# Shared down products in banks of their own, and a routed gather list made one block later

## The edit

The last four tiles' shared down products get accumulators in other banks, and their waits for earlier adds go or change. The second shared down product moves behind the last shared up product. The first group's weights are made in block 0. The second group's places, list and tokens are each made one block later, and ScalarE's token columns and GpSimd's gathers of blocks 5 to 18 follow by one block.

```diff
-        sd_ps = [bankQ[:, 1, 0:D], y_acc]
+        sd_ps = [bankQ[:, 1, 0:D], y_acc, bankQ[:, 1, 0:D], y_acc,
+                 bankQ[:, 0, 0:D], bankR[:, 0, 0:D], bankQ[:, 1, 0:D], y_acc]
...
                 pe.wait_ge(s_lo, JS * (hf + 1))
-                wait(pe, xf_ok, n - 1)
+                if n in (2, 3):
+                    pe.wait_ge(xf_ok, n - 1)
+                if n == 4:
+                    pe.wait_ge(s_gate, 2 * JS)
+                if n in (6, 7):
+                    pe.wait_ge(xf_ok, n - 3)
...
             shared_down(0)
-            shared_down(1)
             token_table(0)
             shared_up(3, 0)
             shared_up(3, 1)
+            shared_down(1)
             shared_down(2)
             shared_down(3)
             e = [expert_of(0)]
             shared_down(4)
             shared_down(5)
+            turn_block(0)
             shared_down(6)
-            turn_block(0)
             shared_down(7)
...
-                if i == 2:
+                if i == 3:
                     token_table(1)
... ScalarE
             shared_silu(2)
+            shared_split(2)
             c = [tokens_of(0)]
-            shared_split(2)
...
-            raise_e(1)
             split_block(0)
...
+                if i > 2 and i + FIRST - 2 - (i == 3) < NBLK:
+                    c.append(tokens_of(i + FIRST - 2 - (i == 3)))
+                silu_block(i)
                 if i == 0:
+                    raise_e(1)
                     act.activation(warm[:, :], mhalf[:, 0:1], ACT.Silu)
-                if i > 1 and i + FIRST - 1 - (i == 2) < NBLK:
-                    c.append(tokens_of(i + FIRST - 1 - (i == 2)))
-                silu_block(i)
                 if i > 0:
                     out_block(i - 1, c[i - 1])
-                if i == 2:
+                if i == 3:
                     c.append(tokens_of(FIRST + 1))
... VectorE
-            list_first()
             shared_gate(2)
             read_logits(7)
+            list_first()
             read_tokens(0)
+            shared_split(2)
             add_shared(0)
-            shared_split(2)
+            shared_gate(3)
             add_shared(1)
-            below_largest(1)
-            shared_gate(3)
+            shared_split(3)
             add_shared(2)
-            shared_split(3)
             add_shared(3)
             add_shared(4)
-            weigh(0)
+            split_block(0)
             add_shared(5)
-            split_block(0)
             add_shared(6)
             add_shared(7)
-            choose(1)
+            below_largest(1)
...
-                if i == 2:
+                if i == 0:
+                    choose(1)
+                if i == 3:
                     read_tokens(1)
                 if i > 0:
                     split_hidden(i - 1)
                 gate_block(i)
                 if i == 0:
                     settle(1)
+                    weigh(0)
+                if i == 1:
+                    read_weights(0)
                     spots(1, 4, 6)
                     spots(1, 6, 8)
-                if i == 1:
-                    read_weights(0)
+                if i == 2:
                     select(1)
                     list_rest()
... GpSimd
             for i in range(NBLK):
                 scatter(i)
-                if i + FIRST < NBLK:
-                    gather(i + FIRST)
+                if i > 0 and i + FIRST - 1 < NBLK:
+                    gather(i + FIRST - 1)
```

More of the change, by code:

```diff
@@ L479, in shared_down @@
                 for j in range(JS):
-                    mm = split3(pe, sd_ps[n % 2], sT[hf][:, 0, j, cols(n % 4)], sT[hf][:, 1, j, cols(n % 4)],
+                    mm = split3(pe, sd_ps[n], sT[hf][:, 0, j, cols(n % 4)], sT[hf][:, 1, j, cols(n % 4)],
                                 w_hi[:, j, UPC:FFC], w_lo[:, j, UPC:FFC], j == 0, j == JS - 1)
@@ L1059, in add_shared @@
                 dve.wait_ge(s_dn, n + 1)
-                dve.scalar_tensor_tensor(xtile(n), sd_ps[n % 2], tg[:, 1:2], xtile(n), ALU.mult, ALU.add).then_inc(xf_ok, 1)
+                dve.scalar_tensor_tensor(xtile(n), sd_ps[n], tg[:, 1:2], xtile(n), ALU.mult, ALU.add).then_inc(xf_ok, 1)
             def below_largest(h):
@@ L1095, in choose @@
                 dve.tensor_scalar(keep[:, t0:t1, :], rank[:, t0:t1, :], 2.0, tg[:, 1:2], ALU.is_lt, ALU.mult).then_inc(wpart, 1)
-                dve.wait_ge(wpart, h * 8 + 1)
+                dve.wait_ge(wpart, h * 3 + 1)
                 dve.tensor_tensor(rest[:, t0:t1, :], rest[:, t0:t1, :], from_end[:, t0:t1].unsqueeze(2).to_broadcast([P, nt, NE]),
@@ L1104, in settle @@
                 dve.wait_ge(place_done, h + 1)
-                dve.wait_ge(wpart, h * 8 + 3)
+                dve.wait_ge(wpart, h * 3 + 3)
                 dve.tensor_tensor(place[:, a:z].rearrange("p (t e) -> p t e", e=NE), place_ps[h][:, t0:t1, :], rest[:, t0:t1, :],
@@ L1131, in weigh @@
                 a, z = t0 * NE, t1 * NE
-                n, k = z - a, h * 8 + 3
+                n, k = z - a, h * 5 + 6
                 dve.wait_ge(lexp_ok, h + 1)
```

## The computation

```python
x = x + tanh(g_xattn[0]) * xattn(layernorm(x), ctx_1024, mask, Wq, Wk, Wv, Wo)
# the second half, on h = layernorm(x), 1024 x 256:
logits = h @ gate_w.T                                  # 4 experts
w, idx = top_k(softmax(logits), 2)
combine = zeros(T, E).at[rows, idx].add(w)
y = 0
for e in range(4):                                     # w1, w3: 512 x 256, w2: 256 x 512
    y = y + combine[:, e:e+1] * ((silu(h @ w1[e].T) * (h @ w3[e].T)) @ w2[e].T)
y = y + (silu(h @ sw1.T) * (h @ sw3.T)) @ sw2.T        # shared expert, 256 hidden
x = x + tanh(g_ffn[0]) * y
```

## Where the time went without the edit

| | before |
| --- | --- |
| median of 3 runs | 236.86 us (235.29 to 236.88) |
| the profiled execution's own time | 237.34 us |
| its span | 235.6 us |
| TensorE matmul busy | 217.5 us (92%) |
| VectorE busy | 149.8 us (64%) |
| ScalarE busy | 117.7 us (50%) |
| GpSimd busy | 122.8 us (52%) |
| mean granted clock of TensorE | 0.982 |

### One profiled run, no edit

One profiled execution on the slowest core, in us unless ns is written; L12 is line 12 of the kernel. 1 busy time (PEld: TensorE's weight loads), 2 busy tenths in 40 slices (PEclk: granted clock), 3 DMA queues, 4 the chain that ended last, 5 costly groups with the idle time before them and its releaser, 6 DMA issues.

```text
span 235.6 us, 4551 instructions
## 1 busy us (share of the span) xinstructions
PE 217.5 (92%) x1474; PEld 186.9 (79%) x1474; DVE 149.8 (64%) x333; ACT 117.7 (50%) x233; POOL 122.8 (52%) x112
## 2 busy tenths in 40 slices
PE   3999999999999999999877999999999999999930
PEld 2787777788899999997766888888988898888920
DVE  2499998999978989798976693463333343343310
ACT  3577777736847566687133524433344434443220
POOL 3233322563799999989445004654645564463222
PEclk9999999999999999999998899999999999999995
DMA  6975354022223345350024102222432244322311
GB/s 206 321 254 199 113 141 153 0 67 70 67 89 100 127 156 159 90 175 29 0 83 154 56 0 47 45 46 47 64 73 46 47 57 65 59 45 27 42 23 22
DMA packets 12916, 20.97 MB, mean 89 GB/s; under 512 B 2048, under 2 KB 7808, under 8 KB 12896
## 3 DMA queue, kind: packets, MB, share of 16 engines
q1 hardware_dynamic: 9248, 15.71, 20.6%
q0 software_dynamic: 3648, 4.98, 13.4%
HBM read 16.10 MB, written 4.59 MB: 88 GB/s over the span
## 4 chain that ended last, share of the span: by engine, by line
PE 77%; DVE 11%; DMA 3%; issue 2%; ACT 2%; POOL 2%; POOLq 1%; ACTq 0%; SPq 0%; DVEq 0%
PE bankQ L245 7%; PE bankQ L247 7%; PE bankQ L246 7%; PE bankR L378 6%; PE bankP L245 6%; PE bankS L245 6%; PE bankP L247 6%; PE bankP L246 6%; PE bankS L247 6%; PE bankS L246 6%; PE bankR L564 3%; PE bankR L416 2%; PE bankP L349 2%; PE bankS L534 2%; DMA out_dram<-probs,tok 2%
## 5 line engine op out<-in xcount | busy, mean ns | idle before, releaser
L1444 POOL DMA_INDIRECT out_dram<-probs,tok x19 | 30.4, 1600 | 52.2 <-ACT probs L819 38.9
L1426 POOL TENSOR_TENSOR reg<-raw,reg 128x768 fp32r<-128x768 f32 x16 | 30.9, 1938 | 3.6 <-ACT reg L768 3.2
L1435 POOL DMA_INDIRECT probs<-x2d,tok x19 | 20.3, 1068 | 13.6 <-ACT tok L810 9.0
L245 PE MATMUL bankS<-reg,hT 128*128 x76 | 21.6, 284 | 1.8 <-DVE hT L1223 1.8
L1223 DVE TENSOR_TENSOR hT<-bankR,hT 128x512 fp32r<-128x512 f32 x19 | 13.1, 690 | 15.1 <-ACT hT L803 15.1
L819 ACT ACTIVATE probs<-bankS,wgt_tab 128x256 f32<-128x256 f32 x14 | 6.6, 474 | 32.2 <-DMA out_dram<-probs,tok 18.3
L246 PE MATMUL bankS<-reg,hT 128*128 x76 | 21.5, 283 | 0.0
L247 PE MATMUL bankS<-reg,hT 128*128 x76 | 21.5, 283 | 0.0
L1214 DVE TENSOR_TENSOR gT_lo<-bankS,gT_hi 128x256 fp32r<-128x256 f32 x19 | 8.0, 422 | 20.7 <-ACT gT_hi L789 20.7
L1394 POOL TENSOR_TENSOR w_lo<-raw,w_hi 128x512 fp32r<-128x512 f32 (+1 forms) x8 | 9.7, 1216 | 19.2 <-ACT w_hi L691 16.3
L245 PE MATMUL bankP<-reg,gT_hi 128*128 x40 | 17.8, 445 | 0.0
(11 more groups left out here) (266 smaller groups left out, 677.9 us busy)
## 6 DMA issues: line engine op xcount, KB each, us to landing
raw<-ffn_dram SPq DMA_DIRECT2D x18, 384.0 KB, 3.2
raw<-kvq_dram SPq DMA_DIRECT2D x6, 384.0 KB, 4.8
probs<-wo_dram SPq DMA_DIRECT2D x8, 256.0 KB, 2.7
x_sb<-x_dram SPq DMA_DIRECT2D x1, 1024.0 KB, 8.1
x2d<-xn SPq DMA_DIRECT2D x8, 128.0 KB, 1.7
out_dram<-x_sb SPq DMA_DIRECT2D x8, 128.0 KB, 1.8
raw<-kvq_dram SPq DMA_DIRECT2D x2, 256.0 KB, 3.5
probs<-x2d,tok POOLq DMA_INDIRECT x19, 2.9
```

Source lines behind the costliest of these rows:

```text
L245: eng.matmul(acc, l_hi, r_hi, start=start, stop=False, **kw)
L1426: pool.tensor_tensor(lo, raw[:, m % RS, :], hi.bitcast(F32), ALU.subtract).then_inc(wf_lo, 1)
L1435: pool.indirect_dma_start(out=x_blk[:, i % 4, :], out_offset=None, in_=x2d[:, :], in_offset=bass.IndirectOffsetOnAxis(ap=tok[:, i:i + 1], ...
L1444: pool.indirect_dma_start(out=out[:, :], out_offset=bass.IndirectOffsetOnAxis(ap=tok[:, i:i + 1], axis=0), in_=y_blk[:, i % 4, :], in_offs ...
```

## On the chip

The edit cost 4.0% of the run time.

| | before | changed |
| --- | --- | --- |
| median of 4 runs, taken together | 236.28 us (235.29 to 236.88) | 247.97 us (244.64 to 251.79) |
| the profiled execution's own time | 237.34 us | 249.75 us |
| its span | 235.6 us | 248.0 us |
| mean granted clock of TensorE in it | 0.982 | 0.977 |

The ratio is 1.0395, with a 95% interval of [1.0332, 1.0459]: slower by 4%.

The account below looks back on a forecast made before the run. The prediction took TensorE to bound the kernel, apart from a poor stretch ahead of the expert blocks. It summed 236.9 - 4 (won back there) + 11 (later gathers) = 243.9 us, given as 243.5, range 239 to 248 us.

Parts of the forecast that it names:

- TensorE bounds the kernel, apart from the stretch ahead of the expert blocks: Whole kernel: TensorE sets the time, except between 121 and 128 us, where it is busy 3.93 of 7.00 us.
- 4 of the 4.8 us lost in that stretch come back: Ahead of the expert blocks: separate banks and one moved shared product win back 4 us of 4.8 us.
- the poor stretch: Ahead of the expert blocks: TensorE idles 3.1 us between 121 and 128 us, then runs at a lower clock.
- the clock loss: In the 4.00 us after 121 to 128 us: granted clock of 0.57, costing about 1.7 us.
- The weights, made in block 0, cost nothing: VectorE in block 0: the weights stand where the places' 2.4 us stood, so nothing is counted for them.
- The gather lands 6.4 us behind the last transpose: Steady blocks: gather issued at 183.62 us lands at 186.5 us; the transpose due at 184.98 us waits about 1.5 us.
- a pair of blocks takes 11.3 us: Steady blocks: the delay recurs over two blocks, 4.86 + 6.4 = 11.3 us a pair where it was 9.7.
- Fourteen gathers, seven pairs, cost about 11 us: Gathers of blocks 5 to 18: about 0.8 us a block lost, about 11 us in all.
- The sum 243.9 us: Whole kernel: 236.9 - 4 + 11 = 243.9 us; slower by over 1% given a chance of 0.84.

## Looking back

### Why the prediction was right in its direction and short in its size

The main cause of the slowdown is GpSimd's order of issue. Each gather of blocks 5 to 18 was moved back by one scatter. In the steady blocks it now stands behind the scatter that is issued only 3.3 us before the transpose which needs the gather is due (at 181.73 and 184.98 us in the trace of the kernel before). From the scatter's issue to the landing of the gather's rows it takes 4.7 us, and TensorE, whose program has the transpose ahead of the block's products, stands idle before every second transpose. Shown both ways: with only this order put back (the gather of block i+5 again behind scatter i) the changed kernel took 234.36 us instead of 247.97, and with only this order moved in the kernel before it took 249.64 us against 235.54. And with the gather of block i+4 issued just ahead of scatter i instead of just behind it, all else as changed, it took 234.34 us.

Point by point, what had been forecast and what came:

- *TensorE bounds the kernel, apart from the stretch ahead of the expert blocks.* Right. That stretch is filled: from 121 to 128 us TensorE is busy 6.92 of 7.00 us where it was 3.93, at full clock behind it.
- *4 of the 4.8 us lost in that stretch come back.* This term was too large. In the traces the transpose of block 2 does start 4.7 us earlier, and 4.35 us earlier in the changed kernel with the order put back. But that kernel's median is only 235.54 - 234.36 = 1.2 us below the kernel before. The sum had no term for the token columns: the gather of block 5 waits for its column and goes out at 143.81 us where it was 143.75 in the kernel before, while TensorE is now early (the rows stand below this list). So TensorE waits 1.3 us there, whether the order is put back or not. With it the gain is 2.5 us instead of 4. For the rest there is a likely reason, that the forecast read the poor stretch from a long execution: the traced one of the kernel before took 237.34 us, 1.8 us above the median of the 19 later runs. Its mean granted clock was 0.982. Of the 19 the three with that clock are the three slowest (237.38 to 237.64 us), and the median one had 0.992. So a typical execution may have had less of the clock loss to win back; no trace of a quicker one was taken, so this is not shown.
- *The weights, made in block 0, cost nothing.* Nothing speaks against it: TensorE's waits for the split of the hidden rows in the first blocks are 1.5 us in the changed kernel and were 1.8 us. No run varied it alone.
- *The gather lands 6.4 us behind the last transpose, so the due one waits about 1.5 us; a pair of blocks takes 11.3 us.* Right: pairs of 11.26 us (184.26 to 195.52 us), with waits of 1.28 us. The gather's issue came 3.43 us behind the transpose and its landing 2.83 us later, each 0.07 us sooner than reckoned. The pair is longer by 1.55 us and the idle time in the row only 1.28 us: 0.1 us comes behind the wait (4.96 us to the next transpose instead of 4.86), and the rest may be that idle time counts from the modelled end of the last matmul.
- *Fourteen gathers, seven pairs, cost about 11 us.* The mechanism was right, and the size came out in part by luck. In the changed kernel TensorE waits seven times, but the first wait is that for the token column of block 5. Six pairs at 1.55 us are 9.3 us. The forecast also took 2.9 us for every transfer, but three in the changed kernel's chain took 3.88, 4.04 and 4.67 us, with waits of 1.52, 2.51 and 3.07 us instead of 1.28, which is 3.3 us more; and in this execution the clock fell twice. In the kernel before with only the order moved all seven waits come from the order, 7 x 1.55 = 10.9 us, and two transfers of 4.01 and 4.10 us, with waits of 1.66 and 2.57 us, add 1.7 us. By the ratios to the kernel before (1.0395 for the changed kernel, 0.9935 with its order put back) the order costs 0.046 of 236 us, 10.9 us, and 12.6 us moved alone (1.0537). By the medians of all runs it is 247.97 - 234.36 = 13.6 us and 249.64 - 235.54 = 14.1 us.
- *The sum 243.9 us, given as 243.5, with 239 to 248.* The measured median, 247.97 us, lies 0.03 us inside the upper edge, which is luck. By the ratio the loss is 0.0395 of 236.3 us, 9.3 us where the sum had 11 - 4 = 7; there the order cost the 11 us and the gain was 1.5 us (0.0065 of 235.5 us) instead of 4. So the mis-sized step is the gain. The medians lie higher; the traced run has longer transfers and a lower clock, for which the sum had no term.

The gather of block 5 in the kernel before, then in the changed one (start us, us, engine, line, operation, tiles, and idle time before it with its releaser, ScalarE's token column):

```profile
143.75 1.08 POOL L1435 DMA_INDIRECT probs<-x2d,tok  x1 [0.97 <-ACT tok L810]
143.81 1.10 POOL L1443 DMA_INDIRECT probs<-x2d,tok  x1 [1.18 <-ACT tok L816]
```

The lower clock of the changed kernel's traced run comes behind the waits and is no cause of its own. Its stages (window, us, then busy us and count of TensorE's matmuls, its weight loads, VectorE, ScalarE and GpSimd, then TensorE's granted clock, the DMA share and GB/s):

```profile
170.00:174.00 4.00, 2.54 (x10) 2.16 (x11) 0.42 (x1) 0.37 (x1) 2.67 (x2) 0.71 0.33 35
174.00:178.00 4.00, 4.00 (x23) 3.53 (x23) 1.38 (x2) 1.38 (x3) 0.00 (x0) 0.87 0.11 33
...
206.00:210.00 4.00, 1.40 (x6) 1.07 (x7) 0.42 (x1) 0.50 (x2) 2.66 (x2) 0.90 0.32 47
210.00:214.00 4.00, 4.00 (x17) 3.40 (x16) 0.72 (x2) 1.38 (x3) 0.00 (x0) 0.68 0.17 38
```

Each fall goes with one of the two longest waits (before the transposes at 171.46 and 208.60 us); a figure between 0.5 and 1 is a mean over a stage in which the engine was at 1.2 GHz for a part and at 2.4 GHz for the rest. Behind these two waits the next transpose comes 6.51 and 6.54 us later, where it otherwise comes 4.95 us later, so the clock costs about 3.2 us; the stages around the shorter waits show 1.00. This closes the account to 0.3 us: the spans of the changed kernel and of the one with the order put back are 248.0 and 232.5 us, 15.5 us apart, and 11.0 us of waits more, six times 0.27 us by which a pair grows beyond its idle time, and 3.2 us of clock make 15.8 us. The Trainium skill has the rule in "TensorE: Matmul & The Clock Gate", section "Part 1: The HAM clock gate (the "warmup" mystery)": the clock is gated to half by how busy TensorE has been, and activity releases it. The trace agrees in that two of the matmuls behind the 2.51 us wait start 0.42 us apart, where the same kinds are otherwise 0.23 us apart:

```profile
172.25 0.63 PE L247 MATMUL bankP<-reg,gT_hi 128*128 x1
172.67 0.63 PE L248 MATMUL bankP<-reg,gT_lo 128*128 x1
```

### What to carry to other kernels

Count the lead of a prefetch in time, not in buffers: from the event behind which its issue stands in the queue, through everything issued in between, to the landing. There were still four gather buffers here, but the issue stood behind a scatter that starts 3.3 us before the transpose is due, and 1.9 us from there to the gather's issue plus 2.8 us of transfer don't fit in that. Where a prefetch and a write-back share one in-order queue, put the prefetch first if its own inputs are ready: that swap alone took the changed kernel from 247.97 to 234.34 us. A wait that looks like 1.5 us can recur in every second block and cost 11 us or more, so look for what the next issue hangs on before counting it once. And measure the gap that a change is to close in a typical execution: the 4.8 us read from one trace here gave 1.2 us in the medians.

### What the runs showed of the hardware that had not been expected

The gather's landing time is not steady. Its median is 2.9 us in all five traces, but the longest took 4.9 us in the kernel before, 5.6 us in the changed kernel, 5.0 us with the order put back, 4.1 us with the order moved alone and 4.8 us with the gather ahead of the scatter. The one of 5.6 us was issued at 125.88 us, ahead of the steady blocks, and made no transpose wait; the longest for which a transpose waited took 4.67 us. In the kernel before, with a block more of lead, the one of 4.9 us (issued at 198.17 us) made TensorE wait nowhere. Why single ones are long was not looked into.

The clock stayed at 1.00 through seven waits, the longest of 2.57 us, in the kernel before with the order moved alone, and fell at waits of 2.51 and 3.07 us in the changed kernel. Why it fell in one and not in the other was not settled; no run varied it by itself.
